# A graph layer on one core: engine steps of four tiles instead of two, windows of 12 tiles, a gather ring of 24

## The chip, the core and the metric

The kernel runs on one core of one Trainium2 chip. The time is device microseconds of one execution; the runs before the change have a median of 1564.63 us. The engines are PE (TensorE, matmuls), DVE (VectorE), ACT (ScalarE), POOL (GpSimd) and SP (SyncE, which here only issues DMAs).

## What is computed

One message-passing layer over 6250 nodes of 256 features and 106250 edges of 64 features, sorted by destination, followed by two layer norms:

```python
ei = jnp.concatenate([x[src], edge_attr], axis=-1)
core = jnp.maximum(ei @ W1 + b1, 0.0) @ W2 + b2
gate = jax.nn.sigmoid(ei @ Wg + bg)
msg = gate * core
agg = jax.ops.segment_sum(msg, dst, num_segments=x.shape[0])
out = agg + x
out = (out - mu) * jax.lax.rsqrt(var + EPS) * gamma + beta
x = _layernorm(x + out, axis=-1)
```

## The kernel before

It has three stages.

**The node table.** The node half of both input products, x @ [W1 | Wg] plus bias, is computed once per node: 49 tiles of 128 nodes, six matmuls of 512 columns each (L483), since every fp32 operand is split in a high and a low fp32r part and three of the four products are kept. DVE adds the bias into one of eight output buffers (L631), and SP stores the tile to DRAM (L289). Before its first store SP issues, in this order, the weights (L243 to L250), the destinations by group in grp_i (L252 to L256: 103 rows of 1024 and one row in two pieces), the index tables, the constants, two copies of b2 (L263), and the start of the node sums (L268). At tiles 10, 12 and 24 DVE also works out from grp_i the lowest and highest destination of each group (L604 to L621), which give each group a window of 128 nodes and the number of passes, one here. SP loads x in seven chunks of seven tiles (L283), ACT makes their high part (L356) and POOL, for all but the first, their low part (L230).

**The edge stage.** 832 tiles of 128 edges. POOL gathers the table rows of each tile's sources with one indirect DMA a tile (gather, L769 and L782) into a ring of 16 tiles. A step, on all engines, is a pair of tiles, k, and 4 pairs are a group; there are 104 groups and 416 pairs. For a pair:

- PE transposes the gathered half for the hidden layer into ps_h (transpose_gathered, L499; two pairs at a time, so one block of eight transposes for four tiles) and adds the edge features' share (front, L512), then adds the edge features' share of the gate into ps_g (L519), which ACT has seeded with the other gathered half (seed_gate, L367).
- ACT takes the relu to h_hi (L394), DVE the remainder h_lo (L663).
- PE multiplies by W2 into ps_c (core, L532), which ACT has seeded with b2 (seed_core, L370).
- ACT takes the sigmoid (L404), DVE multiplies it with ps_c to msg (message, L638), ACT splits off m_hi (msg_high, L374) and DVE m_lo (msg_low, L642).
- DVE builds sel, a 0/1 matrix from edge to node of the window (L669), and PE sums the messages of the group in one PSUM bank with it (segment, L547). After the last pair of a group ACT copies the bank (copy_sum, L382), and POOL adds it to the node sums in DRAM with an indirect DMA (add_sum, L795).
- SP loads the edge features half a group at a time (L304); DVE splits them (ea_high L650, ea_low L654).

The order of the steps on each queue is written out by hand and skewed: PE runs front(k), core(k-1), segment(k-3) (pe_group, L552 on); ACT and DVE have theirs in act_group (L384) and dve_group (L657). ps_h, ps_g and ps_c have two banks each, one for even and one for odd pairs. A gather waits until the pair that used its slots a ring ago has been read (L775). The gathers can begin once the whole table is stored.

**The norms.** When the last add has landed, SP loads the sums in 17 chunks (L319), and DVE, ACT and POOL apply both norms. The change does not touch this stage.

Of the kernel before, what the change touches and what calls it, by code (L numbers as in the profile page):

```python
# [22 lines left out]
I32 = mybir.dt.int32  # L23
# [7 lines left out]
TPG = 8  # L31
PPG = TPG // 2
GROUPS = -(-E // (TPG * P))
TILES = GROUPS * TPG
PAIRS = GROUPS * PPG
GE = TPG * P
HALF = GE // 2
# [9 lines left out]
SLOTS = 2 * TPG  # L47
USES = TILES // SLOTS
# [4 lines left out]
def gnn_program(nc, xT, x, src_t, dst_t, dst, eaT, w1, b1, w2, b2, wg, bg, gamma, beta, ident_d, iota_d, out):  # L53
    assert NT == XC * XCHUNKS and 0 < NREST <= P
    node_table = nc.dram_tensor("node_table", (N, 2 * H), F32).ap()
    node_sum = nc.dram_tensor("node_sum", (SUM_ROWS, H), F32).ap()
    with ExitStack() as ctx:
# [6 lines left out]
        bank = [ctx.enter_context(nc.psum_tensor(f"bank{i}", [P, 512], F32)) for i in range(8)]  # L64

        ps_h = [bank[i][:, :].rearrange("p (c e) -> p c e", c=2) for i in (0, 1)]
        ps_g = [bank[i][:, :].rearrange("p (t f) -> p t f", t=2) for i in (2, 3)]
        ps_c = [bank[i][:, :].rearrange("p (t f) -> p t f", t=2) for i in (4, 5)]
        ps_sum = bank[6][:, 0:H]
        ps_misc = bank[7]  # L70
# [16 lines left out]
        b2_b = sb("b2_b", [P, 2, H])  # L87
# [10 lines left out]
        grp_i = sb("grp_i", [GROUPS, GE], I32)  # L98
        grp_min = sb("grp_min", [GROUPS, 1])
        grp_max = sb("grp_max", [GROUPS, 1])  # L100
        grp_span = sb("grp_span", [GROUPS, 1])
        grp_diag = sb("grp_diag", [GROUPS, 2, GROUPS])
        win_base = sb("win_base", [P, GROUPS])
        win_clip = sb("win_clip", [P, GROUPS])
        sum_idx = sb("sum_idx", [P, GROUPS], I32)
# [5 lines left out]
        ea_raw = sb("ea_raw", [DE, 2, HALF])  # L111
        ea_st = sb("ea_st", [P, PPG, 2 * P], F32R)
        h_hi = sb("h_hi", [P, 2, 2, 2 * P], F32R)
        h_lo = sb("h_lo", [P, 2, 2, 2 * P], F32R)
        gate = sb("gate", [P, 2, 2, H])
        msg = sb("msg", [P, 2, 2, H])
        m_hi = sb("m_hi", [P, 2, 2, H], F32R)
        m_lo = sb("m_lo", [P, 2, 2, H], F32R)
        sel = sb("sel", [P, PPG, 2, WIN], F32R)
        win_sum = sb("win_sum", [P, H])  # L120
# [20 lines left out]
        gat = sb("gat", [P, SLOTS, 2 * H])  # L141
# [27 lines left out]
        gathered = [sem(f"gathered{i}") for i in range(SLOTS)]  # L169
# [32 lines left out]
        C_LOADS = 5  # L202
# [38 lines left out]
        def _(sp):  # L241
# [10 lines left out]
            sp.dma_start(grp_i[0:GROUPS - 1, :], dst[0:(GROUPS - 1) * GE].rearrange("(g e) -> g e", e=GE)).then_inc(indices_loaded, 16)  # L252
            rest = E - (GROUPS - 1) * GE
            sp.dma_start(grp_i[GROUPS - 1:GROUPS, 0:rest], dst[(GROUPS - 1) * GE:E][None, :]).then_inc(indices_loaded, 16)  # L254

            sp.dma_start(grp_i[GROUPS - 1:GROUPS, rest:GE], dst[E - (GE - rest):E][None, :]).then_inc(indices_loaded, 16)  # L256
# [5 lines left out]
            for t in range(2):  # L262
                sp.dma_start(b2_b[:, t, :], b2[None, :].to_broadcast([P, H])).then_inc(consts_loaded, 16)  # L263
# [32 lines left out]
            with sp.Fori(0, more + 1) as ps:  # L296
                pass_start(sp, ps)
                for h in range(2):
                    sp.dma_start(ea_raw[:, h, :], eaT[0, :, h * HALF:(h + 1) * HALF]).then_inc(ea_loaded[h], 16)
                with sp.Fori(1, GROUPS) as g:  # L300
                    for h in range(2):

                        sp.wait_ge(ea_lo_done, (ps * GROUPS + g) * PPG + (2 * h + 2 - PPG))
# [581 lines left out]
```

## Time and profile before

| | us |
|---|---|
| median of 3 runs | 1564.63 (1564.02 to 1566.09) |
| the profiled execution | 1566.01 |
| its span in the trace | 1564.2 |
| PE busy in the span | 1422.5 (91%) |
| DVE busy | 1311.8 (84%) |
| ACT busy | 1191.4 (76%) |
| POOL busy | 1140.2 (73%) |

The span runs from the first to the last instruction in the trace; the execution's own time is taken outside it and is 1.8 us longer. Busy time is an average over the three stages, so the stages are read one by one: the node table up to about 106 us, the edge stage up to about 1466 us, then the norms. In rows of the profile an arrow points from what is read to what is written, and "idle" or a bracket names what ended the wait before an instruction.

### The profile page before, as it was taken

What the parts mean: (1) busy time and instruction counts of PE and PEld (TensorE: products, weight loads), DVE (VectorE), ACT (ScalarE), POOL (GpSimd) and SP (SyncE); (2) the same over time, 40 slices, a digit from 0 to 9 for tenths busy, and PEclk for the clock granted to TensorE, in tenths of its full rate; (3) what the DMA queues carried; (4) which work ended last, traced back from release to release, by engine and by line L of the source; (5) the groups of instructions that cost most, each with busy time, mean ns of one, the idle gap of its engine ahead of it and who ended that gap; (6) DMA issues with size and microseconds to landing.
All of it is one profiled execution on the core that took longest, in us unless ns stands there. A gap on an engine that the chain in (4) does not pass through costs nothing.

```text
span 1564.2 us, 39580 instructions
## 1 busy us (share of the span) xinstructions
PE 1422.5 (91%) x11948; PEld 1404.8 (90%) x11948; DVE 1311.8 (84%) x2847; ACT 1191.4 (76%) x2330; POOL 1140.2 (73%) x980
## 2 busy tenths in 40 slices
PE   4969999999999999999999999999999999999300
PEld 3749999999999999999999999999999999999300
DVE  2538888888888888888888888888888888888697
ACT  1118888888888888888888888888888888888466
POOL 1437777777777777777777777777777777777464
PEclk9979999999999999999999999999999999999655
DMA  6977777777777777777777777777777777777563
GB/s 228 334 238 200 196 193 188 192 194 191 194 193 193 194 193 192 193 194 194 193 193 194 194 192 194 194 193 194 194 193 192 194 193 192 192 192 192 178 202 119
DMA packets 117599, 307.61 MB, mean 197 GB/s; under 512 B 20518, under 2 KB 36347, under 8 KB 117453
## 3 DMA queue, kind: packets, MB, share of 16 engines
q0 software_dynamic: 81536, 231.80, 56.7%
q1 hardware_dynamic: 35741, 75.22, 14.5%
q10 hardware_dynamic: 288, 0.26, 0.1%
q14 instruction: 28, 0.23, 0.1%
q8 instruction: 6, 0.10, 0.0%
HBM read 274.21 MB, written 39.39 MB: 200 GB/s over the span
## 4 chain that ended last, share of the span: by engine, by line
PE 89%; DVE 6%; DMA 2%; SPq 2%; ACT 1%; issue 0%; POOL 0%; ACTq 0%; POOLq 0%; DVEq 0%
PE bank L532 38%; PE bank L512 14%; PE bank L519 13%; PE bank L547 13%; PE bank L499 8%; PE bank L483 3%; DVE n_bn L718 2%; DVE n_nm L746 2%; DMA node_table<-n_sum 1%; DVE n_sum L756 1%; SPq L254 0%; DVE n_mv L728 0%; ACT n_sum L448 0%; DMA gat<-node_table,src_idx 0%; SPq L261 0%
## 5 line engine op out<-in xcount | busy, mean ns | idle before, releaser
L782 POOL DMA_INDIRECT gat<-node_table,src_idx x832 | 887.1, 1066 | 273.5 <-issue 252.6
L532 PE MATMUL bank<-w_hi,h_lo 128*128 128x256 f32 x1664 | 471.7, 283 | 0.0
L532 PE MATMUL bank<-w_lo,h_hi 128*128 128x256 f32 x1664 | 471.6, 283 | 0.0
L532 PE MATMUL bank<-w_hi,h_hi 128*128 128x256 f32 x1664 | 471.6, 283 | 0.0
L394 ACT ACTIVATE h_hi<-bank 128x512 fp32r<-128x512 f32 x416 | 248.5, 597 | 227.2 <-PE bank L512 227.2
L663 DVE SCALAR_TENSOR_TENSOR h_lo<-bank,h_hi 128x512 fp32r<-128x512 f32 x416 | 287.9, 692 | 155.4 <-ACT h_hi L394 149.1
L532 PEld LDWEIGHTS bank<-w_hi,h_lo 128*128 128x128 f32 x1664 | 320.1, 192 | 0.0
L532 PEld LDWEIGHTS bank<-w_lo,h_hi 128*128 128x128 f32 x1664 | 319.8, 192 | 0.0
L532 PEld LDWEIGHTS bank<-w_hi,h_hi 128*128 128x128 f32 x1664 | 319.7, 192 | 0.0
L642 DVE TENSOR_TENSOR m_lo<-msg,m_hi 128x512 fp32r<-128x512 f32 x416 | 281.7, 677 | 1.4 <-ACT m_hi L374 1.4
L638 DVE TENSOR_TENSOR msg<-bank,gate 128x512 f32<-128x512 f32 x416 | 281.3, 676 | 1.5 <-PE bank L532 1.5
L374 ACT ACTIVATE m_hi<-msg 128x512 fp32r<-128x512 f32 x416 | 259.3, 623 | 2.2 <-DVE msg L638 2.2
L367 ACT ACTIVATE bank<-gat 128x512 f32<-128x512 f32 x416 | 251.1, 604 | 0.0
L370 ACT ACTIVATE bank<-b_b 128x512 f32<-128x512 f32 x416 | 250.7, 603 | 0.0
L404 ACT ACTIVATE gate<-bank 128x512 f32<-128x512 f32 x416 | 245.3, 590 | 0.3 <-PE bank L519 0.3
L512 PE MATMUL bank<-ea_st,we_hi 128*128 128x256 f32 x832 | 231.7, 301 | 0.0
L547 PE MATMUL bank<-m_hi,sel 128*128 128x256 f32 x832 | 217.7, 283 | 1.4 <-DVE m_lo L642 1.3
L519 PE MATMUL bank<-we_hi,ea_st 128*128 128x256 f32 x832 | 218.0, 284 | 0.7 <-ACT bank L367 0.7
L547 PE MATMUL bank<-m_lo,sel 128*128 128x256 f32 x832 | 218.0, 284 | 0.0
L519 PE MATMUL bank<-we_lo,ea_st 128*128 128x256 f32 x832 | 217.6, 283 | 0.0
L512 PE MATMUL bank<-ea_st,we_lo 128*128 128x256 f32 x832 | 216.7, 282 | 0.0
L795 POOL DMA_INDIRECT node_sum<-win_sum,sum_idx x104 | 169.3, 1628 | 47.7 <-ACT bank L367 26.5
(66 smaller groups left out, 2271.4 us busy)
## 6 DMA issues: line engine op xcount, KB each, us to landing
ea_raw<-in_eaT SPq DMA_DIRECT2D x208, 128.0 KB
gat<-node_table,src_idx POOLq DMA_INDIRECT x832, 3.8
node_table<-n_sum SPq DMA_DIRECT2D x48, 256.0 KB, 6.9
n_x<-in_x SPq DMA_DIRECT2D x16, 384.0 KB, 3.7
n_sum<-node_sum SPq DMA_DIRECT2D x16, 384.0 KB, 3.9
out<-n_sum SPq DMA_DIRECT2D x16, 384.0 KB, 2.4
x_raw<-in_xT SPq DMA_DIRECT2D x6, 896.0 KB, 10.2
node_sum<-in_x SPq DMA_DIRECT2D x6, 896.0 KB
```

Of the source, the lines that this page charges most:

```text
L367: nc.scalar.activation(ps_g[j % 2], gat[:, t:t + 2, H:], ACT.Copy).then_inc(g_seeded, 1)
L370: nc.scalar.activation(ps_c[j % 2], b2_b[:], ACT.Copy).then_inc(c_seeded, 1)
L374: nc.scalar.activation(m_hi[:, p], msg[:, p], ACT.Copy).then_inc(mhi_done, 1)
L394: nc.scalar.activation(h_hi[:, p], ps_h[p], ACT.Relu).then_inc(hhi_done, 1)
L512: mm = nc.tensor.matmul(ps_h[p][:, c, :], w[:, c * P:(c + 1) * P], ea, start=False, stop=(c == 1 and w is we_lo), skip_group_check=True)
L519: mm = nc.tensor.matmul(ps_g[p][:, t, :], ea[:, t * P:(t + 1) * P], w[:, H:], start=False, stop=(w is we_lo), skip_group_check=True)
L532: mm = nc.tensor.matmul(ps_c[p][:, t, :], a[:, p, c, t * P:(t + 1) * P], b[:, c, :], start=False, stop=(t == 1 and i == len(terms) - 1), s ...
L547: mm = nc.tensor.matmul(ps_sum, sel[:, j, t, :], m[:, p, t, :], start=(j == 0 and t == 0 and m is m_hi), stop=(j == PPG - 1 and t == 1 and ...
L638: nc.vector.tensor_tensor(msg[:, p], ps_c[p], gate[:, p], ALU.mult).then_inc(msg_done, 1)
L642: nc.vector.tensor_tensor(m_lo[:, p], msg[:, p], m_hi[:, p].bitcast(F32), ALU.subtract).then_inc(mlo_done, 1)
L663: nc.vector.scalar_tensor_tensor(out=h_lo[:, p], in0=ps_h[p], scalar=0.0, in1=h_hi[:, p].bitcast(F32), op0=ALU.max, op1=ALU.subtract).then ...
L782: nc.gpsimd.indirect_dma_start(gat[:, slot, :], None, node_table, bass.IndirectOffsetOnAxis(ap=src_idx[:, col:col + 1], axis=0)).then_inc( ...
```

## The change

The step of all engines becomes a quad of four tiles (208 quads). Each of ps_h, ps_g and ps_c is now one buffer of two banks, and ACT's and DVE's operations on them are 1024 columns wide in place of 512; msg, m_hi and m_lo have one buffer each, h_hi, h_lo, gate and sel two. A group of the segment sum has 12 tiles, three quads, so that there are 70 windows, the last of a single quad; win_sum has two buffers. The ring has six quads, 24 tiles, with one semaphore for the four gathers of a quad. SP loads the edge features of three quads with one DMA. grp_i is loaded as 69 rows of 1536 and a last row that repeats the last window's 266 destinations; b2 is copied four times.

The orders on the queues change with it: PE runs transposes(q), segment(q-3), front(q), core(q-1); ACT seed_core(q-1), relu(q), the window copy in every third cycle, m_hi(q-2), sigmoid(q), seed_gate(q+1); DVE message(q-2), the high edge features of q+1, sel(q-2), the low ones, h_lo(q), m_lo(q-2). POOL gathers quad o once quad o-6 has been read and adds window g behind the gather of quad 11 + 3g.

The core of the diff:

```diff
+TPQ = 4
+QPG = 3
+QE = TPQ * P
+TPG = TPQ * QPG
+WE = TPG * P
+GE = QE
+QUADS = GROUPS = -(-E // QE)
+TILES = QUADS * TPQ
+WINS = -(-QUADS // QPG)
+RING = 2 * QPG
+BLOCKS = QUADS // RING
+TAIL = QUADS - BLOCKS * RING
+USES = [-(-(QUADS - s) // RING) for s in range(RING)]
...
+        ps_hb, ps_gb, ps_cb = ps("ps_hb", 2), ps("ps_gb", 2), ps("ps_cb", 2)
+        ps_sb, ps_mb = ps("ps_sb", 1), ps("ps_mb", 1)
+        ps_h = ps_hb[:].rearrange("p a (c e) -> p a c e", c=2)
+        ps_g = ps_gb[:].rearrange("p a (t f) -> p (a t) f", t=2)
+        ps_c = ps_cb[:].rearrange("p a (t f) -> p (a t) f", t=2)
+        ps_sum = ps_sb[:, 0, 0:H]
...
+        ea_raw = sb("ea_raw", [DE, 2, QPG, QE])
+        ea_st = sb("ea_st", [P, 2, QE], F32R)
+        h_hi = sb("h_hi", [P, 2, 2, 2, 2 * P], F32R)
+        h_lo = sb("h_lo", [P, 2, 2, 2, 2 * P], F32R)
+        gate = sb("gate", [P, 2, TPQ, H])
+        msg = sb("msg", [P, TPQ, H])
+        m_hi = sb("m_hi", [P, TPQ, H], F32R)
+        m_lo = sb("m_lo", [P, TPQ, H], F32R)
+        sel = sb("sel", [P, 2, TPQ, WIN], F32R)
+        win_sum = sb("win_sum", [P, 2, H])
...
+        gat = sb("gat", [P, RING, TPQ, 2 * H])
...
+            full = (WINS - 1) * WE
+            sp.dma_start(grp_i[0:WINS - 1, :], dst[0:full].rearrange("(g e) -> g e", e=WE)).then_inc(indices_loaded, 16)
+            rest = E - full
+            reps = WE // rest
+            sp.dma_start(grp_i[WINS - 1:WINS, 0:reps * rest].rearrange("o (r e) -> o r e", e=rest),
+                         dst[full:E][None, None, :].to_broadcast([1, reps, rest])).then_inc(indices_loaded, 16)
+
+            sp.dma_start(grp_i[WINS - 1:WINS, reps * rest:WE],
+                         dst[full:full + WE - reps * rest][None, :]).then_inc(indices_loaded, 16)
...
+            for t in range(TPQ):
...
+                def load_ea(g, h, n=QPG):
+
+                    sp.dma_start(ea_raw[:, h, 0:n],
+                                 eaT[bass.ds(g * QPG, n)].rearrange("q d e -> d q e")).then_inc(ea_loaded[h], 16)
+
+                def load_next(g, h, n=QPG):
+
+                    sp.wait_ge(ea_lo_done, ps * QUADS + (g - 1) * QPG)
+                    load_ea(g, h, n)
...
+            def seed_core(q, first=False):
+                if not first:
+
+                    act.wait_ge(msg_done, q)
...
+            def act_cycle(ps, b, i, n=2 * RING, last=False):
+
+                q = ps * QUADS + (b * RING + i)
+                if n >= 1:
+                    seed_core(q - 1, first=n == 1)
+                act.wait_ge(h_ready, q + 1)
+                if n >= 2:
+
+                    act.wait_ge(core_ready, q - 1)
+                nc.scalar.activation(h_hi[:, i % 2], ps_h, ACT.Relu).then_inc(hhi_done, 1)
+                if n >= RING - 1 and i % QPG == QPG - 1:
+
+                    copy_sum(q - QPG, ps * WINS + (b * 2 + i // QPG - 1), (i // QPG + 1) % 2, first=n < RING + QPG)
+                if n >= 2:
+                    msg_high(q - 2, first=n == 2)
+                act.wait_ge(g_ready, q + 1)
+                if n >= 2:
+
+                    act.wait_ge(msg_done, q - 1)
+                nc.scalar.activation(gate[:, i % 2], ps_g, ACT.Sigmoid).then_inc(gate_done, 1)
+                if not last:
+
+                    act.wait_ge(gate_done, q + 1)
+                    seed_gate(ps, b, i + 1)
...
+            def pe_cycle(ps, b, i, n=RING):
+
+                q = ps * QUADS + (b * RING + i)
+                transpose_gathered(ps, b, i, q, first=n == 0)
+                if n >= 3:
+                    segment(q - 3, (i + 1) % 2, ps * WINS + (b * 2 + (i // QPG - 1)), i % QPG, first=n == 3)
+                front(q, i % 2)
+                if n >= 1:
+                    core(q - 1, (i + 1) % 2)
...
+                segment(q - 3, (QUADS - 3) % 2, gc - 1, 1)
+                core(q - 1, (QUADS - 1) % 2)
+                segment(q - 2, (QUADS - 2) % 2, gc - 1, 2)
+                segment(q - 1, (QUADS - 1) % 2, gc, 0, last=True)
...
+            def message(q, p, first=False):
+
+                dve.wait_ge(core_ready, q + 1)
+                dve.wait_ge(gate_done, q + 1)
+                if not first:
+
+                    dve.wait_ge(mlo_done, q)
...
+            def dve_cycle(ps, b, i, n=RING, last=False):
+
+                o = b * RING + i
+                q, p = ps * QUADS + o, i % 2
+                if n >= 2:
+                    message(q - 2, p, first=n == 2)
+                if not last:
+                    h, j = (i + 1) // QPG % 2, (i + 1) % QPG
+                    g = ps * (WINS // 2) + (b if i + 1 < RING else b + 1)
+                    ea_high(q + 1, 1 - p, g, h, j, first=n == 0)
+                if n >= 2:
+                    select(q - 2, p, dst_rel[:, bass.ds(o * TPQ - 2 * TPQ, TPQ)], first=n <= 3)
+                if not last:
+                    ea_low(q + 1, 1 - p, h, j)
+                hidden_low(q, p)
+                if n >= 2:
+                    msg_low(q - 2)
...
+            def gather(ps, o):
+                i, use = o % RING, o // RING
+                if use > 0:
+
+                    pool.wait_ge(h_ready, ps * QUADS + (o - RING + 1))
+                    pool.wait_ge(g_seeded, ps * QUADS + (o - RING + 1))
+
+                    pool.wait_ge(gathered[i], ps * (64 * USES[i]) + 64 * use)
                     waited()
-                for t in range(2 * j, 2 * j + 2):
-                    col, slot = g * TPG + t, odd * TPG + t
+                for t in range(TPQ):
+                    col = o * TPQ + t
                     nc.gpsimd.indirect_dma_start(
-                        gat[:, slot, :], None, node_table,
-                        bass.IndirectOffsetOnAxis(ap=src_idx[:, col:col + 1], axis=0)).then_inc(gathered[slot], 16)
+                        gat[:, i, t, :], None, node_table,
+                        bass.IndirectOffsetOnAxis(ap=src_idx[:, col:col + 1], axis=0)).then_inc(gathered[i], 16)
 
             def add_sum(ps, g):
...
+                for o in range(QUADS):
+                    gather(ps, o)
+                    if o >= RING + 5 and (o - RING - 5) % QPG == 0:
+                        add_sum(ps, (o - RING - 5) // QPG)
+                for g in range((QUADS - RING - 6) // QPG + 1, WINS):
+                    add_sum(ps, g)
```

## Rows read from the trace of the kernel before

**Rows 1.** The page: busy time of the engines; the chain that ended last, by engine.

```profile
PE 1422.5 (91%) x11948; PEld 1404.8 (90%) x11948; DVE 1311.8 (84%) x2847; ACT 1191.4 (76%) x2330; POOL 1140.2 (73%) x980
...
PE 89%; DVE 6%; DMA 2%; SPq 2%; ACT 1%; issue 0%; POOL 0%; ACTq 0%; POOLq 0%; DVEq 0%
```

**Rows 2.** Busy time by stretch, 800 to 1000: busy us (instructions), clock, DMA share, GB/s.

```profile
800.00:1000.00 200.00, 200.00 (x1738) 200.00 (x1737) 175.99 (x373) 166.05 (x326) 157.64 (x140) 1.00 0.73 192
```

**Rows 3.** Timeline of PE: start us, us, line, operation, count; two stretches.

```profile
126.59 0.28 PE L547 MATMUL bank<-m_lo,sel 128*128 128x256 f32 x1
126.71 0.80 PE L499 MATMUL bank<-ident_r,gat 128*128 128x128 f32 x8
127.35 0.35 PE L512 MATMUL bank<-ea_st,we_hi 128*128 128x256 f32 x1
...
1449.67 0.79 PE L499 MATMUL bank<-ident_r,gat 128*128 128x128 f32 x8
```

**Rows 4.** Groups by line and shape: count, busy us, mean ns, idle before.

```profile
L642 DVE TENSOR_TENSOR m_lo<-msg,m_hi 128x512 fp32r<-128x512 f32 x416 | 281.7, 677 | 1.4 <-ACT m_hi L374 1.4
...
L591 DVE TENSOR_TENSOR wtab_lo<-wtab_raw,wtab_hi 128x1024 fp32r<-128x1024 f32 x1 | 1.2, 1225 | 8.9 <-ACT wtab_hi L347 8.9
...
L347 ACT ACTIVATE wtab_hi<-wtab_raw 128x1024 fp32r<-128x1024 f32 x1 | 1.1, 1056 | 6.1 <-DMA wtab_raw<-in_wg 6.1
```

**Rows 5.** Timeline of SP's DMA queue at the start: start us, us in issue.

```profile
8.14 0.37 SPq L252 DMA_DIRECT2D grp_i<-in_dst  x1
8.56 7.34 SPq L254 DMA_DIRECT2D grp_i<-in_dst  x1
...
19.06 3.92 SPq L261 DMA_DIRECT2D iota_part<-in_iota_d  x1
23.02 2.48 SPq L263 DMA_DIRECT2D b_b<-in_b  x2
...
27.87 1.31 SPq L289 DMA_DIRECT2D node_table<-n_sum  x2
```

**Rows 6.** Busy time by stretch, 20 to 24: last two columns DMA share and GB/s.

```profile
20.00:24.00 4.00, 4.00 (x19) 3.22 (x18) 1.93 (x3) 0.00 (x0) 0.24 (x1) 1.00 0.15 47
```

**Rows 7.** Timeline of DVE and then the chain of waits, in the node table stage.

```profile
37.87 1.29 DVE L631 TENSOR_TENSOR n_sum<-bank,bias_tab 128x512 f32<-128x512 f32 x2 [8.89 <-DMA node_table<-n_sum]
...
44.01 1.21 DVE L606 TENSOR_REDUCE grp_max<-grp_i 104x1 f32<-104x1024 int32 x1
...
47.84 8.66 PE bank L483 x36
```

**Rows 8.** Timeline of the first gathers, the first transposes and ScalarE's first step.

```profile
108.05 1.01 POOL L782 DMA_INDIRECT gat<-node_table,src_idx  x1 [0.30 <-issue]
...
110.62 0.95 POOL L782 DMA_INDIRECT gat<-node_table,src_idx  x1 [0.30 <-issue]
...
112.07 0.50 PE L499 MATMUL bank<-ident_r,gat 128*128 128x128 f32 x2 [1.44 <-DMA gat<-node_table,src_idx]
112.09 1.28 ACT L367 ACT_TABLE_LOAD   x1 [29.88 <-DMA gat<-node_table,src_idx]
```

**Rows 9.** Chain of waits at the end of the edge stage: start us, us, what.

```profile
1460.30 0.73 PE bank L547 x4
...
1461.13 0.39 ACT win_sum L382
...
1462.29 3.81 DMA node_sum<-win_sum,sum_idx
```

**Rows 10.** The page's groups for GpSimd, then its timeline beside VectorE's.

```profile
L782 POOL DMA_INDIRECT gat<-node_table,src_idx x832 | 887.1, 1066 | 273.5 <-issue 252.6
...
L795 POOL DMA_INDIRECT node_sum<-win_sum,sum_idx x104 | 169.3, 1628 | 47.7 <-ACT bank L367 26.5
...
801.11 0.68 DVE L642 TENSOR_TENSOR m_lo<-msg,m_hi 128x512 fp32r<-128x512 f32 x1
...
801.29 1.33 POOL L782 DMA_INDIRECT gat<-node_table,src_idx  x1 [0.30 <-issue]
```

More of the change, by code:

```diff
@@ L62, in sem, with ps @@
             return ctx.enter_context(nc.semaphore(name))
[L64 to L70, printed above, removed]
+        def ps(name, banks):
+            return ctx.enter_context(nc.psum_tensor(name, [P, banks, 512], F32))
+        ps_hb, ps_gb, ps_cb = ps("ps_hb", 2), ps("ps_gb", 2), ps("ps_cb", 2)
[4 more added lines that the diff above has]
+        ps_sum = ps_sb[:, 0, 0:H]
+        ps_misc = ps_mb[:, 0, :]
         ident = sb("ident", [P, P])
@@ new lines, in front @@
+            def front(q, p):
+                pe.wait_ge(ea_lo_done, q + 1)
+                for half in range(2):
+                    ea = ea_st[:, p, half * 2 * P:(half + 1) * 2 * P]
+                    for c in range(2):
+                        for w in (we_hi, we_lo):
+                            mm = nc.tensor.matmul(ps_h[:, half, c, :], w[:, c * P:(c + 1) * P], ea, start=False,
+                                                  stop=(c == 1 and w is we_lo), skip_group_check=True)
+                mm.then_inc(h_ready, 1)
+                pe.wait_ge(g_seeded, q + 1)
+                for t in range(TPQ):
+                    for w in (we_hi, we_lo):
+                        mm = nc.tensor.matmul(ps_g[:, t, :], ea_st[:, p, t * P:(t + 1) * P], w[:, H:],
@@ new lines, in message, with msg_low @@
+            def message(q, p, first=False):
+                dve.wait_ge(core_ready, q + 1)
+                dve.wait_ge(gate_done, q + 1)
+                if not first:
+                    dve.wait_ge(mlo_done, q)
+                nc.vector.tensor_tensor(msg[:], ps_c, gate[:, p], ALU.mult).then_inc(msg_done, 1)
+            def msg_low(q):
+                dve.wait_ge(mhi_done, q + 1)
+                nc.vector.tensor_tensor(m_lo[:], msg[:], m_hi[:].bitcast(F32), ALU.subtract).then_inc(mlo_done, 1)
@@ new lines, in select, with hidden_low @@
+            def select(q, p, rel, first=False):
+                if not first:
+                    dve.wait_ge(seg_done, q - 1)
+                nc.vector.tensor_tensor(sel[:, p], iota_row[:, None, :].to_broadcast([P, TPQ, WIN]),
+                                        rel[:, :, None].to_broadcast([P, TPQ, WIN]), ALU.is_equal).then_inc(sel_ready, 1)
+            def hidden_low(q, p):
+                dve.wait_ge(hhi_done, q + 1)
+                nc.vector.scalar_tensor_tensor(out=h_lo[:, p], in0=ps_h, scalar=0.0, in1=h_hi[:, p].bitcast(F32),
+                                               op0=ALU.max, op1=ALU.subtract).then_inc(hlo_done, 1)
```

363 lines of the change are left out of this document (123 added, 240 removed).

## The prediction

> **What bounds the kernel now.** I read the page first, for which engine the end hangs on: the chain that ended last is 89% PE, and PE is busy 91% of the span while VectorE has 84% and ScalarE 76% [rows 1]. A share of the span mixes stages, so the busy time by stretch comes next: in the edge stage PE has 200.00 of 200.00 us, at the full clock, VectorE 176, ScalarE 166 [rows 2]. The timeline then says whether that busy PE is also an unstalled one. A 256-column matmul starts every 0.12 us, a block of eight transposes takes 0.64 us (126.71 to 127.35), and two such blocks that lie 205 four-tile steps apart, the third and the last of 208, start at 126.71 and 1449.67: 6.453 us for four tiles [rows 3]. The code gives four tiles 48 matmuls and 8 transposes: 48 x 0.12 + 0.64 = 6.40. So 0.05 us of 6.45 is all that is not matmul work, 11 us over 208 steps, and part of it is the switch from transposes to matmuls, which stays.
>
> **The steady edge stage: 0.** The change keeps the number of matmuls, their shapes and one block of eight transposes for four tiles. It halves the steps of VectorE and ScalarE and doubles their width; both engines have idle time, so their saving is worth nothing while PE is bound, if each wider step still arrives in time. That must be worked out, since ps_h, ps_g and ps_c each lose their second buffer: a step of four tiles now fills both banks. A 1024-column step costs 1.06 us on ScalarE and 1.23 on VectorE; the 512-column two-input steps, select and the low half of the edge features, 0.68, which I also take for the high half [rows 4]. Per cycle of 6.45 us ScalarE then needs 5 x 1.06 and a third of the 0.39 us copy of the window sum [rows 9], 5.4; VectorE 3 x 1.23 + 3 x 0.68 = 5.7. Both fit.
>
> The order on each queue decides the rest. Put 0 at the transposes of quad q, and 0.2 us for a matmul's end to reach the next engine (an estimate: a matmul's row of 0.28 against its 0.12 spacing [rows 3]). PE: transposes to 0.64, segment(q-3) to 1.6, front's h half to 2.56, its gate half to 3.52, core(q-1) to 6.4.
> - Relu 2.8 to 3.8, the window copy in one cycle of three, VectorE's h_lo 3.9 to 5.1. The next transposes, which wait for it, come at 6.45: 1.3 to spare.
> - m_hi 3.8 to 4.9 (5.3 with the copy), m_lo 5.3 to 6.5. segment(q-2) wants it at 7.1: 0.6 to spare, the tightest.
> - core(q-1) ends, message 1.23, the new seed_core 1.06, with hand-overs 2.6. core(q) comes 3.5 after the end of core(q-1) (transposes, segment, front): 0.9 to spare.
> - gate to 6.4 and the next seed_gate to 7.4, wanted at 9.0: 1.6 to spare.
>
> Every wait on PE is met, so PE stays at 6.453 and this term is 0. It cannot go far below: the same matmuls are issued. Above, see the rivals.
>
> **GpSimd's queue: 0.** Its rows add up to 887 + 253 us for the gathers and their issue and 169 + 27 for the window adds, 1336, nearly the whole steady stage of 208 x 6.453 = 1342 [rows 10]. It is full, though it never stops PE. 104 window adds of 1.63 with about 0.3 before each become 70, 34 x 1.93 = 66 us that GpSimd gets back, and the ring of 24 lets it run further ahead. The window add is put after the gather of quad 11 + 3g, whose own wait ends in the cycle that copies window g, so the gathers behind it lose no time. SP's edge loads are now 384 KB for three quads, issued a window (19 us) ahead: off the path.
>
> **The start: -7.** The node table stage has a hole. VectorE waits 8.89 us for the first table store to land, since its eight output buffers are full; PE goes back to back only from 47.84 [rows 7]. The first store is issued at 27.87, as SP's queue was held up: 7.34 us in the DMA behind the load of grp_i, 3.92 in iota_part, 1.22 for each copy of b2, where the grp_i load itself took 0.37 to issue [rows 5]. This is no lack of bandwidth: from 20 to 24 us the DMA share is 0.15, 47 GB/s [rows 6]. The load of grp_i has 103 rows, a prime number that does not divide over 16 engines; the 412 KB trickle on few of them and what SP issues next queues behind. The change makes it 69 rows = 3 x 23. The two ends for this: the hold stays, and the two added copies of b2 cost 2 x 1.22 = 2.4 more; or the hole of 8.89 goes entirely. I take the second, nearest to the idle DMA engines of that stretch, less what is late next: the two reductions of grp_i go from 1024 to 1536 columns, half as long again as 1.21 us [rows 7], 2 x 0.6 = 1.2 us on VectorE between table tiles, and 0.7 (an estimate) for the third chunk of x, which SP issues behind the second store. -8.89 + 1.9 = -7. From there to the last table tile PE runs as before, so the gain is kept.
>
> The page "DMA: Bandwidth & Descriptors" of the Trainium skill, section "Why a DMA increments its semaphore by 16 and not by 1", says that a DMA is spread over the largest number of engines up to 16 that divides its slowest dimension. By that rule 103 rows sit on one engine and 69 on three, and the hold would shrink to about a third rather than stay; the 0.15 of DMA share agrees.
>
> **The fill: +2.** The first pair began when its second tile had landed, 112.07, 4.0 us after its gather was issued at 108.05; a quad needs the fourth, issued at 110.62, so 114.6 [rows 8]. From there by hand: the table load of 1.28 us to 115.9 [rows 8], seed 117.0, relu to 118.6, the second table load and the sigmoid to 120.9, the second seed to 121.9, seed_core(0) to 122.9, front(1) on PE to 123.7, core(0) to 126.6. There the third quad's transposes start, against 126.71 in the old kernel [rows 3], but 12 core and 4 segment matmuls that the old one had behind it, 1.9 us, are still to come. Ends: 1.3, and 3.9 if the whole 2.6 us of delay and half of ScalarE's longer steps stay.
>
> **The drain: +2.9.** From the last transposes at 1449.67 to the end of the last segment step at 1461.03 [rows 3, 9] less 0.16 of pipeline, PE needed 11.2 us for 9.3 of work (72 matmuls, 8 transposes): 1.9 idle. After the change core(207) waits for message(206) and its seed, 2.6 less segment(205)'s 0.96 = 1.6, and the last segment waits for message, m_hi, m_lo of a whole quad, 1.23 + 1.06 + 1.23 and 0.5 of hand-overs, less segment(206)'s 0.96, = 3.1: 4.7 idle. The tail behind it, copy and a window add of 3.81 us to its landing [rows 9], stays. Ends: 2 and 4. The norm stage is not touched.
>
> **Sum.** 0 - 7 + 2 + 2.9 = -2.1 us. The profiled execution took 1566.01 us for a span of 1564.2; the runs shown have a median of 1564.63, so it stands 1.4 us above them. Carried over to the median: 1562.5.
>
> **Rivals.**
> A. As worked out, 1562.5, between 1558 and 1567. I call under 1561.5 faster and over 1567.8 slower (0.2%, about what a measurement can tell from no change).
> B. Faster: the whole 8.89 us hole goes without the 1.9, the fill costs 1.3, the drain 2: -5.6, 1559. For it: DMA is idle there. Against: the third chunk of x becomes the next wait.
> C. The hold on SP's queue stays, as if 69 rows were no better than 103. +2.4 + 1.2 + 2 + 2.9 = +8.5, 1573. For it: the added b2 copies stand in that very queue. Against: fewer and longer rows that divide by three.
> D. A new stall on PE in each cycle, m_lo before segment(q-2). It decides once m_lo is later than my hand-laid time by 0.6 us; 0.2 us beyond that costs 208 x 0.2 = 42 us, about 1604. For it: every PSUM buffer is now single. Against: the slack above, and that three other waits have more.
> E. GpSimd becomes the bound. A gather of 0.95 us with 0.30 before it [rows 8] took 1.33 when VectorE's m_lo, started 0.18 us before it, was still running [rows 10], and m_lo lasts 1.23 now. Four gathers 4 x 1.25, a third of an add, 0.64, and a full m_lo, 1.23, are 6.9 of 6.45: +0.45 x 208 = 94, 1656, if each m_lo catches a gather whole. Against: a gather waits only for what is left of the m_lo that it meets, and between the ends of two m_lo, 6.45 us apart, five gathers of 1.25 find room where four are needed. The page "SBUF — State Buffer" of the Trainium skill, section "Who interferes with whom", speaks for E: a VectorE instruction with two SBUF inputs and a GpSimd one that reads SBUF share a port, held for the whole instruction. The 1.33 agrees.
> That the change does nothing at all is excluded: steps, windows and loads all differ in the diff.
>
> **How the numbers follow.** A 0.69 (faster 0.25, same 0.38, slower 0.06), B 0.09, C 0.12, D 0.06, E 0.04. Faster 0.25 + 0.09 = 0.34, same 0.38, slower 0.28. The range takes A, B and C with their ends, 1556.5 to 1573.5, and leaves out D and E and the outermost ends.
>
> **What would show it.** SP's DMA after the grp_i load issued in well under 7 us, the first table store near 20 us, and no 8.89 us wait on VectorE. PE 200.00 of 200.00 in the edge stage and transposes 6.45 us apart. The first quad's transposes 2.6 us later against the first gather. A PE wait for m_lo, seed_core or h_lo would put D in its place, one for gathers E; a first store still near 28 us, C.

## The result, and the profile after

The changed kernel takes 1555.07 us (median of 4 runs, 1553.95 to 1556.54) against 1565.14 for the kernel before in the same session: a ratio of 0.9936 [0.9919, 0.9954], 10 us faster. The forecast was no change, 1562.5, within 1556.5 and 1573.5; the time lies below its low end. The profiled execution took 1554.21 us for a span of 1551.7, 12.5 less than the span before.

The busy line of the page, and the edge stage by stretch, answer to [rows 1, 2]:

```profile
PE 1409.4 (91%) x11948; PEld 1391.7 (90%) x11948; DVE 1218.0 (78%) x1600; ACT 1124.3 (72%) x1256; POOL 1041.2 (67%) x946
```

```profile
core 0: us, PE busy (x) PEld busy (x) DVE busy (x) ACT busy (x) POOL busy (x), PEclk, DMA share, GB/s
800.00:1000.00 200.00, 200.00 (x1751) 200.00 (x1751) 162.72 (x188) 157.72 (x167) 144.48 (x136) 1.00 0.70 190
```

PE is still busy in all of the 200 us, at the same clock, and yet it gets through 1751 matmuls where it did 1738 [rows 2]. An engine that was busy without a gap has become 0.8% faster. The timeline of PE, its transposes in the fill and for the last quad, gives the period without the error of cut edges:

```profile
119.44 0.86 PE L519 MATMUL ps_hb<-ident_r,gat 128*128 128x128 f32 x8 [0.83 <-DMA gat<-node_table,src_idx]
124.95 0.81 PE L519 MATMUL ps_hb<-ident_r,gat 128*128 128x128 f32 x8
...
1430.59 0.80 PE L519 MATMUL ps_hb<-ident_r,gat 128*128 128x128 f32 x8
```

(1430.59 - 124.95) / 204 = 6.400 us a quad, against 6.453 [rows 3]. Over 205 quads that is 10.9 us. The matmuls stand closer: in the chain of waits before, a block of core for two tiles, 12 matmuls, takes 1.44 us, 0.120 each; after, a block for four tiles, 24 matmuls, takes 2.86 (shown with the drain below), 0.119 each.

```profile
1341.77 1.44 PE bank L532 x12
```

The start: SP's queue, then VectorE, then the chain of waits, for [rows 5, 7].

```profile
8.31 0.81 SPq L263 DMA_DIRECT2D grp_i<-in_dst  x1
...
11.96 6.17 SPq L274 DMA_DIRECT2D b_b<-in_b  x4
...
20.49 2.52 SPq L300 DMA_DIRECT2D node_table<-n_sum  x2
```

```profile
30.58 1.34 DVE L645 TENSOR_TENSOR n_sum<-ps_hb,bias_tab 128x512 f32<-128x512 f32 x2 [1.64 <-DMA node_table<-n_sum]
...
35.33 1.74 DVE L620 TENSOR_REDUCE grp_max<-grp_i 70x1 f32<-70x1536 int32 x1
37.10 2.02 DVE L622 TENSOR_TENSOR grp_span<-grp_max,grp_min 70x1 f32<-70x1 f32 x1
```

```profile
40.33 8.63 PE ps_hb L506 x36
```

The DMA behind the grp_i load is issued in 0.81 us where it took 7.34, the first store comes at 20.49 instead of 27.87, VectorE's hole is 1.64 instead of 8.89, and PE runs back to back from 40.33 instead of 47.84. The first gather, one ahead of the first that [rows 8] shows, moves from 106.59 to 99.06:

```profile
106.59 1.15 POOL L782 DMA_INDIRECT gat<-node_table,src_idx  x1 [20.26 <-DMA node_table<-n_sum]
```

```profile
99.06 1.15 POOL L809 DMA_INDIRECT gat<-node_table,src_idx  x1 [20.26 <-issue]
```

The last of VectorE's rows, grp_span, subtracts 70 elements and takes 2.02 us. It ends at 39.12, when GpSimd ends the low part of a chunk of x, at 39.11:

```profile
35.08 4.03 POOL L237 TENSOR_TENSOR x_lo<-x_raw,x_hi 128x1792 fp32r<-128x1792 f32 x1 [14.72 <-ACT x_hi L376]
```

In the kernel before grp_span took 1.35 and ended at 46.61, that x_lo at 46.59. All 16 profiled executions of whole kernels have one small VectorE step that ends with this x_lo, within 0.1 us. That GpSimd holds VectorE there is read from these ends; no experiment tests it.

The drain, in the chain of waits (start, length, piece):

```profile
1434.30 2.86 PE ps_cb L549 x24
1437.16 0.02 issue
1437.18 1.24 DVE msg L655
1438.42 0.02 issue
1438.44 1.04 ACT ps_cb L393
1439.48 0.04 issue
1439.52 3.11 PE ps_cb L549 x24
1442.63 0.96 PE ps_sb L563 x8
...
1443.99 1.05 ACT m_hi L400
1445.05 0.02 issue
1445.07 1.24 DVE m_lo L659
1446.30 0.14 issue
1446.44 2.06 PE ps_sb L563 x8
```

The two waits are those that the prediction set out: the last core waits for message and seed, the last segment for message, m_hi and m_lo. That segment takes 2.06 us for eight matmuls that need 0.96; by stretch (PE's busy time and count, its granted clock, the DMA share, GB/s):

```profile
1434.00:1446.00 12.00, 8.20 (x67) 1.00 0.00 0
1446.40:1448.40 2.00, 1.96 (x8) 0.50 0.53 66
```

PE had been idle for 2.8 us in front of it, and the granted clock was 0.50 there, the lower of its two levels (1.2 and 2.4 GHz).

**Where the time went**, in the two profiled executions: first gather -7.53; from it to the third four-tile transposes 20.38 us against 20.12, +0.26; from there to the last transposes 1311.15 against 1322.96, -11.81 (10.9 of it the shorter period, 0.9 the first cycle, which has no segment); from there to the end 121.09 against 114.53, +6.56. Together -12.5, the whole difference. All but one part is near the prediction. So the question is why PE, with the same matmuls, needs 0.053 us less for four tiles.

### The profile page after: what moved, and what is told of

Read it like the earlier page. It is cut to its first block, busy times and chain, and to the rows that moved or that the text cites. A ratio compares the mean times of both kernels' runs of the same rounds, so it can differ in the third digit from the quotient of the medians.

```text
span 1551.7 us, 33609 instructions
## 1 busy us (share of the span) xinstructions
PE 1409.4 (91%) x11948; PEld 1391.7 (90%) x11948; DVE 1218.0 (78%) x1600; ACT 1124.3 (72%) x1256; POOL 1041.2 (67%) x946
## 4 chain that ended last, share of the span: by engine, by line
PE 89%; DVE 6%; DMA 3%; ACT 1%; POOL 1%; issue 1%; SPq 0%; ACTq 0%; POOLq 0%; DVEq 0%
PE ps_cb L549 38%; PE ps_sb L563 14%; PE ps_hb L531 13%; PE ps_gb L538 13%; PE ps_hb L519 8%; PE ps_hb L506 4%; DVE n_bn L747 2%; DVE n_nm L775 2%; DMA node_table<-n_sum 1%; DVE n_sum L785 1%; POOL gat L809 1%; DMA x_raw<-in_xT 1%; DVE n_mv L757 0%; DMA gat<-node_table,src_idx 0%; ACT n_sum L471 0%
## 5 line engine op out<-in xcount | busy, mean ns | idle before, releaser
L549 PE MATMUL ps_cb<-w_hi,h_hi 128*128 128x256 f32 x1664 | 469.1, 282 | 1.4 <-ACT ps_cb L393 1.4
L549 PE MATMUL ps_cb<-w_hi,h_lo 128*128 128x256 f32 x1664 | 469.2, 282 | 0.0
L549 PE MATMUL ps_cb<-w_lo,h_hi 128*128 128x256 f32 x1664 | 468.6, 282 | 0.0
L685 DVE SCALAR_TENSOR_TENSOR h_lo<-ps_hb,h_hi 128x1024 fp32r<-128x1024 f32 x208 | 254.8, 1225 | 157.4 <-ACT h_hi L419 157.4
L655 DVE TENSOR_TENSOR msg<-ps_cb,gate 128x1024 f32<-128x1024 f32 x208 | 254.8, 1225 | 92.7 <-PE ps_cb L549 92.7
L549 PEld LDWEIGHTS ps_cb<-w_hi,h_hi 128*128 128x128 f32 x1664 | 313.4, 188 | 1.6 <-ACT ps_cb L393 1.6
L549 PEld LDWEIGHTS ps_cb<-w_hi,h_lo 128*128 128x128 f32 x1664 | 313.5, 188 | 0.0
L549 PEld LDWEIGHTS ps_cb<-w_lo,h_hi 128*128 128x128 f32 x1664 | 313.4, 188 | 0.0
L659 DVE TENSOR_TENSOR m_lo<-msg,m_hi 128x1024 fp32r<-128x1024 f32 x208 | 253.8, 1220 | 2.0 <-ACT m_hi L400 2.0
L563 PE MATMUL ps_sb<-m_hi,sel 128*128 128x256 f32 x832 | 221.8, 299 | 2.9 <-DVE m_lo L659 2.9
```

The costliest lines, as they stand in the source:

```text
L549: mm = nc.tensor.matmul(ps_c[:, t, :], a[:, p, t // 2, c, (t % 2) * P:(t % 2 + 1) * P], b[:, c, :], start=False, stop=(t % 2 == 1 and n == ...
L563: mm = nc.tensor.matmul(ps_sum, sel[:, p, t, :], m[:, t, :], start=(j == 0 and t == 0 and m is m_hi), stop=((j == QPG - 1 or last) and t = ...
L655: nc.vector.tensor_tensor(msg[:], ps_c, gate[:, p], ALU.mult).then_inc(msg_done, 1)
L659: nc.vector.tensor_tensor(m_lo[:], msg[:], m_hi[:].bitcast(F32), ALU.subtract).then_inc(mlo_done, 1)
L685: nc.vector.scalar_tensor_tensor(out=h_lo[:, p], in0=ps_h, scalar=0.0, in1=h_hi[:, p].bitcast(F32), op0=ALU.max, op1=ALU.subtract).then_in ...
```

## Experiments

All times are medians of runs beside the kernel before (1564.8 to 1565.8 in each set). "Count" is the number of PE's matmuls between 800 and 1000 us, 1738 before, 1751 after; the period is taken between starts of transposes in the trace. Rows of a stretch show PE's busy time and count, its granted clock, the DMA share and GB/s.

**1. PE's order in the changed kernel.** The segment goes behind the front:

```diff
-                if n >= 3:
-                    segment(q - 3, ...)
                 front(q, i % 2)
+                if n >= 3:
+                    segment(q - 3, ...)
```

> The changed kernel with the segment product moved behind the two front products (transposes, front, segment, core). Its steady period of one quad was 6.400 us against 6.453 us before, with no wait of the PE in either; what differs is the space from one matmul to the next, 0.1186 against 0.120 us. Theory 'order' (what stands behind the transposes sets the spacing): with the front behind them again the period goes back to 6.45 us or some value between, 1560 to 1566 us. Theory 'syncs' (half as many waits and signals in PE's stream): the period stays 6.40, 1555 us. Theory 'steps' (wider ACT and DVE operations disturb PE's reads less): 6.40, 1555 us. In all of them m_hi waits for the segment 1.9 us longer, which may add a PE wait for the gate seed of up to 0.5 us a quad.

1557.52 us, count 1749, period 6.413, PE busy in all of the 200 us.

Order moves the period, but by a quarter of the difference only.

**2. PE's order in the kernel before.**

```diff
-                    if not first or j >= 3:
-                        segment(k - 3, ...)
+                    if j % 2 == 1:
+                        for d in (1, 0):
+                            if not first or j - d >= 3:
+                                segment(k - 3 - d, ...)
```

> The kernel before with the segment products of two pairs side by side at the end of each four tiles; waits, signals and ACT and DVE steps are as they were. Theory 'order' (block lengths or their sequence): the period of four tiles moves away from 6.453 us, toward 6.40. Theories 'syncs' and 'steps': it stays at 6.453 us where PE does not wait, 1565 us; a PE wait for the gate seed of up to 0.4 us per four tiles may come on top (up to 85 us), and then only the spacing inside the blocks tells.

1794.18 us: PE waits for win_sum (47.7 us), for h_lo (44.5) and longer in gaps that the trace puts down to nothing. Where a block runs on, its matmuls are 0.120 apart again after some ten. By itself it settles little.

**3. The waits and signals.**

```diff
+                for t in range(TPQ):
+                    if t % 2 == 0:
+                        pe.wait_ge(c_seeded, q + 1)
+                        pe.wait_ge(hlo_done, q + 1)
...
+                    if t == 1:
+                        mm.then_inc(extra, 1)
```

(in the core, whose two waits stood ahead of the loop; likewise in the other blocks.)

> The changed kernel with the waits and signals of the kernel before put back into PE's stream: each block waits again in its middle for what has already come, and a spare semaphore is raised there. Theory 'syncs': the period goes back from 6.400 to 6.453 us, 1566 us (11 us more). Theories 'order' and 'steps': 6.400 us, 1555 us.

1555.38 us, count 1751, period 6.400. "Syncs" is out: the spacing is the same matmul for matmul, within 1 to 2 ns.

**4. The start alone, in the kernel before.**

```diff
-            sp.dma_start(grp_i[0:GROUPS - 1, :], ...)
+            for a, z in ((0, 96), (96, GROUPS - 1)):
+                sp.dma_start(grp_i[a:z, :], ...)
```

> The kernel before with the load of the group indices split in 96 and 7 rows in place of 103, and nothing else: the start term alone. If the start is worth what the table phase shows (7.5 us) and it all reaches the end: 1557.5 us. If later work is what sets the end (a store, a gather): 1565 us.

1557.51 us, ratio 0.9952 [0.9934, 0.997]. SP's queue and the first store:

```profile
7.90 0.88 SPq L253 DMA_DIRECT2D grp_i<-in_dst  x2
8.82 0.22 SPq L255 DMA_DIRECT2D grp_i<-in_dst  x1
...
18.40 1.97 SPq L290 DMA_DIRECT2D node_table<-n_sum  x2
```

VectorE waits for no store any more. The first gather is issued at 96.32, 10.3 us earlier, and the medians differ by 8.3. The start term holds, and an edit of two lines (and of the counts that wait for these loads) would have had it in the old kernel.

**5 to 7. ACT and DVE steps, PE's loop, PE's blocks.**

```diff
-                nc.scalar.activation(ps_c, b2_b[:], ACT.Copy).then_inc(c_seeded, 1)
+                nc.scalar.activation(ps_c[:, 0:2], b2_b[:, 0:2], ACT.Copy)
+                nc.scalar.activation(ps_c[:, 2:4], b2_b[:, 2:4], ACT.Copy).then_inc(c_seeded, 1)
```

(all eight steps that PE's blocks hang on, the edge features and sel apart.)

> The changed kernel with every ACT and DVE step on h, gate, message and seed made as two operations of one bank each, as before the change (the signal on the second); PE's program is untouched. Theory 'steps' (the operations of one bank disturb PE's reads or writes, 0.120 us a matmul instead of 0.1186): the period goes to 6.453 us, 1566 us. Theory 'order' (PE's own sequence of blocks of eight and twenty-four matmuls sets it): 6.400 us where PE doesn't wait, 1555 us; ACT has about 0.6 us a quad to spare for its five added starts, and if that is too little a wait of PE shows in the trace at the block that waits, apart from the spacing.

1556.28 us, count 1753, period 6.400: "steps" is out.

```diff
-                with pe.Fori(1, GROUPS // 2) as half:
+                with pe.Fori(1, GROUPS // 4) as two:
+                    for half in range(2):
```

> The kernel before with PE's loop unrolled to 32 tiles a turn in place of 16 (the changed one has 24), nothing else. Theory 'loop' (the turn of PE's loop, or its length, sets the spacing): the period of four tiles leaves 6.453 us, toward 6.40, 1555 to 1560 us. Theories 'order' and 'steps': 6.453 us, 1565 us.

1564.97 us, count 1738: the loop is out.

In the third run the changed kernel's pe_cycle takes front, core and segment of tiles 0 and 1, then of 2 and 3.

> The changed kernel with PE's blocks cut to pairs and taken in the order of the kernel before (front, core, segment of the first two tiles, then of the second two); ACT and DVE steps stay four tiles wide. They then wait for the second front, and PE for them, by estimate 1 to 3 us a quad: 1750 to 2200 us. What counts is the space of matmuls inside the blocks that wait for nothing. Theory 'order': a flat 0.120 us there. Theory 'steps': a mean of 0.1186 us, uneven from one to the next (0.112 to 0.122), as in the changed kernel.

2696.84 us, count 939. PE is busy in 153.97 of the 200 us, its granted clock falls to 0.78 in the mean, and no block is left to read the spacing from. Undecided.

**8. A try at the rest of the hole.** The four loads of b2 are issued behind stores 31 to 34, with a semaphore of their own.

> The changed kernel with the four loads of b2 (6.17 us of SP's queue ahead of the first table store) issued behind table stores 31 to 34. The wait of DVE for a store's slot that is left, 1.64 us, should go: 1553.4 us against 1555.1; no difference if the small statistics steps, which come next, or the gathers set the table's end.

1559.78 us (1553.07 to 1563.16), ratio 0.996 [0.9946, 0.9974]: no gain. The first store goes out at 18.37, 2.1 us earlier, yet VectorE still waits for stores (us, times, longest):

```profile
DVE n_sum L647 <- DMA node_table<-n_sum: 2.9, 2, 2.2
```

So the b2 loads are not what is left of the hole; its cause is open. Behind it VectorE loses 3.3 us more: casting ident takes 3.56 us in place of 0.22. It starts behind GpSimd's x_lo and ends with it, at 35.32 and 35.23.

```profile
31.21 4.02 POOL L238 TENSOR_TENSOR x_lo<-x_raw,x_hi 128x1792 fp32r<-128x1792 f32 x1 [11.15 <-PE ps_hb L508]
31.76 3.56 DVE L618 CAST ident_r<-ident 128x128 fp32r<-128x128 f32 x1
```

**9 and 10. PE alone.** Two kernels in which PE runs the edge matmuls on constant buffers, no other engine at work, in loops that differ in order; the first with the changed kernel's buffers, the second with those of the kernel before. They leave out the node table, the messages and the norms. T stands for transposes, S segment, Fh and G the two halves of front, C core.

```python
T(p), S(1 - p), Fh(p), G(p), C(1 - p)                     # loop 1: order of the changed kernel
T(p), Fh(p, (0,)), G(p, lo), C(p, lo), S(p, lo), ...      # loop 2: order of the kernel before
```

> PE alone: twelve loops of ten turns of eight tiles, each with the 56 matmuls of four tiles (8 transposes, 8 + 8 front, 24 core, 8 segment) in another order, with the addresses and shapes of the changed kernel, no wait, and no other engine at work; the node table, messages and norms are left out, and the output is x copied. Theory 'order' (PE's spacing follows from its own sequence): the first loop, in the order of the changed kernel (transposes, segment, front, core), takes 6.400 us per four tiles and the second, in the order of the kernel before (transposes, then front, core, segment by pairs, twice), 6.453; the third (transposes, front, segment, core, as in the run with the segment moved) 6.413. If other engines or the gathers take part: all three the same, or not these numbers. The other loops look for which change of order does it: fronts by halves; segments side by side; core ahead of segment; transposes by pairs; no transposes (then a flat 0.120 us a matmul if transposes alone loosen the spacing); core alone; transposes in two places; core right behind the transposes; segment in two parts.

> PE alone again, now with the buffers, banks and pair indices of the kernel before: ten loops of five turns of sixteen tiles, in ten orders, no waits, no other engine at work; the node table, messages and norms are left out and the output is x copied. In the loops with the buffers of the changed kernel, the order of before (fronts, core, segment by pairs) took 6.403 us per four tiles and not 6.453. Theory 'PE alone' (which of the buffers, banks and lags of the kernel before PE meets decides): the first loop, before's very program, takes 6.453 us with a flat 0.120 us a matmul. Theory 'other engines' (its 0.120 us needs ACT, DVE or the gathers): it takes about 6.40 us here too. The second loop (before's buffers, the changed kernel's order) says by the first theory which of the two it follows: 6.40 if the order, 6.45 if the buffers.

With the changed kernel's buffers the first three loops take 6.403, 6.403 and 6.414 us, those with all 56 matmuls between 6.398 and 6.486, so order does matter there. With the buffers of before, the eight loops with one block of transposes all take 6.453 or 6.454, the changed kernel's order among them. 100 us of loops 1 and 2 of each:

```profile
200.00:300.00 100.00, 100.00 (x878) 1.00 0.00 0
330.00:430.00 100.00, 100.00 (x877) 1.00 0.00 0
```

```profile
201.00:301.00 100.00, 100.00 (x871) 1.00 0.00 0
332.00:432.00 100.00, 100.00 (x871) 1.00 0.00 0
```

So no other engine, no order and no step is needed for the old period: the buffers are enough. My theory of the order fell here. The buffers' shapes differ, and so do their addresses. A place is here an address within a partition modulo 256 bytes. The weights lie at 160, and the operands that the edge stage writes at 160 before and at 32 after; the sizes of the declared buffers, each rounded up to 32 bytes, give the same distances, 0 and 128. That is an accident: with 70 windows for 104 groups, grp_diag and the three tables of windows behind it shrink by 640 bytes, while the other changes of size ahead of the operands are multiples of 256; so the operands move by 128 modulo 256.

**11 to 13. The address.**

> PE alone, in the order of the changed kernel, sixteen loops of ten turns of eight tiles: between loops the operands that the edge stage writes (edge features, hidden, messages, selections) move on by 32 bytes within each SBUF partition, while the weights and the gathered rows stay. The weights' addresses are 160 modulo 512; the moving operands' are 416 in the kernel before (256 away from the weights') and 288 in the changed one. Theory 'address' (PE loses time where the two operands that it reads at once lie a whole 256 bytes apart): loops 5 and 13, at 416 and 160, take 6.453 us per four tiles with a flat 0.120 us a matmul, the first loop (288) takes 6.400, and the others lie at or below 6.45. Theory 'not address' (the split into buffers, or their parity): all sixteen alike. The node table, messages and norms are left out; the output is x copied.

All operands that the edge stage writes move together; the weights and the gathered rows stay. Loops 1 to 9, at 32, 64, 96, 128, 160, 192, 224, 0 and again 32:

```profile
199.00:299.00 100.00, 100.00 (x878) 1.00 0.00 0
329.00:429.00 100.00, 100.00 (x873) 1.00 0.00 0
459.00:559.00 100.00, 100.00 (x882) 1.00 0.00 0
589.00:689.00 100.00, 100.00 (x887) 1.00 0.00 0
717.00:817.00 100.00, 100.00 (x869) 1.00 0.00 0
848.00:948.00 100.00, 100.00 (x880) 1.00 0.00 0
978.00:1078.00 100.00, 100.00 (x886) 1.00 0.00 0
1106.00:1206.00 100.00, 100.00 (x876) 1.00 0.00 0
1236.00:1336.00 100.00, 100.00 (x878) 1.00 0.00 0
```

Periods 6.403, 6.443, 6.373, 6.340, 6.454, 6.387, 6.340, 6.413, then the same eight again. The worst place, 160, is that of the weights and of the kernel before; two places, 128 and 224, are better than the changed kernel's.

The operands of the two whole kernels, moved by 128 bytes; 384 unused bytes behind them keep the place of all that follows:

```diff
+        pad_lo = sb("pad_lo", [P, 32])
         ea_raw = sb("ea_raw", ...)
...
+        pad_hi = sb("pad_hi", [P, 96])
         win_sum = sb("win_sum", ...)
```

> The kernel before with 128 unused bytes a partition put ahead of the edge-stage buffers, and 384 behind them, so that every buffer behind keeps its place modulo 512; no instruction changes. Theory 'address': the period of four tiles goes from 6.453 to 6.400 us, 205 x 0.053 = 11 us: 1554 us. Theory 'not address': 1565 us.

1554.78 us, ratio 0.9934 [0.9917, 0.9951], period 6.403:

```profile
800.00:1000.00 200.00, 200.00 (x1751) 1.00 0.73 195
```

> The changed kernel with the same 128 bytes of padding, which put its edge-stage buffers at 416 modulo 512, where those of the kernel before lie. Theory 'address': the period goes from 6.400 to 6.453 us and the time to 1566 us, so that the change as such would be worth nothing beside its start. Theory 'not address': 1555 us.

1566.44 us, ratio 1.001 [1.0, 1.0019], period 6.453:

```profile
800.00:1000.00 200.00, 200.00 (x1738) 1.00 0.71 188
```

128 unused bytes make the old kernel as fast as the changed one, with the hole at its start still there, and undo the change's gain.

**14. Which operand.**

> PE alone, order of the changed kernel, 36 loops of four turns of eight tiles: from the best place of the sweep (all edge-stage operands at 128 modulo 256, weights at 160, 6.340 us) one operand alone is moved through the other seven places 32 bytes apart: the edge features, the hidden rows, the selections, the messages, the gathered rows. If two operands read together must differ, each class has its own bad place and the blocks that read it go to 0.120 us a matmul there (hidden at 160: the core's 24 matmuls, by 0.05 us at most); if one block's place sets the pace of all the blocks, any of them at 160 brings 6.45. The node table, messages and norms are left out; the output is x copied.

From 6.333 us with all at 128. Blocks are timed from their first matmul to the first of the next block. Moving the hidden rows alone changes the core's 24 matmuls: 2.80 us at 128, 2.88 at 64, 2.87 at 160 (periods 6.417 and 6.420). Moving the edge features alone changes the front's gate half: 0.91 us at 96, 0.96 at 160 (6.320 and 6.373). Selections, messages and gathered rows give 6.321 to 6.358. Each class acts mainly on the blocks that read it; no single one brings 6.453. That only equal places hurt is not so: for the hidden rows 64 is as bad as 160.

**15 to 18. The best places, and pairs against quads.**

> The changed kernel with 96 unused bytes ahead of its edge-stage buffers, which puts them at 128 modulo 256, the place that gave 6.340 us per four tiles with PE alone. If PE still sets the pace: 205 x 0.060 = 12.4 us less than the changed kernel, 1542.7 us. If another engine is the next bound at 6.40 us, little: 1550 to 1555 us, and a wait of PE for it shows.

> The kernel before, pairs and all, with the group indices loaded in 96 and 7 rows and its edge-stage buffers moved by 224 bytes to 128 modulo 256: the start term and the address without the change itself. If both add up: 1565 - 7.5 - 205 x 0.113 = 1534 us. If its ACT or DVE steps, narrower than the changed kernel's, become the bound: up to 1557 us, with a wait of PE.

1542.99 us (period 6.340) and 1537.78 us (6.350), ratios 0.9854 [0.9838, 0.9871] and 0.983 [0.9814, 0.9846]. PE waits for nothing in either steady stage, with a count of 1769 and 1765; of the first:

```profile
800.00:1000.00 200.00, 200.00 (x1769) 1.00 0.72 195
```

> The kernel before with the group indices loaded in 96 and 7 rows and each class of operands at its own best place of the class sweep, modulo 256: edge features 96 (0.013 us per four tiles less than at 128), messages 64 (0.012), gathered rows 32 (0.006), hidden and selections 128. If the three add up: 6.350 - 0.031 = 6.319 us, 205 x 0.031 = 6.4 less than with all at 128, 1531.5 us. If a gain at one place is lost at the next block: 1538 us.

> The changed kernel with the same places. If the gains add up: 6.340 - 0.031 = 6.309 us, 1536.6 us; else 1543 us. Beside the pairs in the same places it says what four-tile steps and windows of 12 tiles are worth with the start and the addresses alike: by the fill and the drain, some 6 us more than the pairs.

1538.31 us (6.347) and 1542.57 us (6.340): the gains of the class sweep don't add up. In the changed kernel the segment's eight matmuls fall from 1.020 to 0.990 us, but the core's 24 rise from 2.804 to 2.829, though their own operands kept their places. The old pairs with the start mended and the buffers moved are the fastest of all runs, and 27 us under the kernel before.

## Why the prediction missed

**The steady edge stage: 0** is the step that failed, in the sentence "It cannot go far below: the same matmuls are issued". It took the 0.12 us from one matmul to the next [rows 3] as the price of a matmul. It was the price at one place in memory: 0.120 at 160 modulo 256, 0.1187 in the changed kernel, 0.117 at 128. Experiments 9 to 13 show it, with other engines and without, by a pad alone. The term is -10.9. That the new period, 6.400, equals the prediction's 48 x 0.12 + 0.64 = 6.40 is chance: the spacing fell, and what is not matmul work stayed (48 x 0.1187 + 0.63 = 6.33, and 0.07 for the first matmul behind the transposes, 0.19 from the next). The rest of the step held: PE waits for nothing in the steady stage, and the slack laid out by hand was enough.

**GpSimd's queue: 0** held; POOL's share fell from 73% to 67% and PE waits for no gather once the ring runs.

**The start: -7** measured -7.5, with what was late next partly another thing: the hole kept 1.64 us, the reductions rose to 1.7 as worked out, and grp_span took 2.02 beside GpSimd's x_lo. So close an agreement is in part luck: over the profiled executions of the changed kernel, and of experiments 1, 3, 5, 13, 15 and 18 with the same start, the first gather lies between 99.06 and 102.38, so the term between -7.5 and -4.2. The four b2 loads took 6.17 us to issue, not 4 x 1.22, and issuing them later gained nothing (experiment 8). The DMA share of 0.15, which the prediction took from 20 to 24 us, lies behind the hold; in the hold itself it was 1.05 (8 to 12 us) and 0.40 (12 to 16). That bandwidth was not the limit is shown by experiment 4, where the same bytes hold nothing up. The page "DMA: Bandwidth & Descriptors" of the Trainium skill, section "Why a DMA increments its semaphore by 16 and not by 1", spreads a DMA over the largest number of engines up to 16 that divides its slowest dimension; the trace agrees in direction, for 69 rows (0.81 us for the next issue, 7.34 with 103) and for 96 and 7 (0.22, experiment 4). The third of the hold that the prediction took from it would be 2.4 us, and no row shows how many engines carried a load.

**The fill, +2, and the drain, +2.9,** 4.9 together, measured +0.3 - 0.9 + 6.6 = 6.0. Mechanisms and places were right; 24 matmuls, 2.9 us, of the 6.6 are work that the new order leaves behind the last transposes (96 matmuls, 72 before) and that the fill and the first cycle were spared, of which the prediction counted 1.9 in its fill. The drain was mis-sized by the last segment's lower clock, 2.06 - 0.96 = 1.1 us.

**Rivals.** B's 1559 is nearest in time, but for a reason of its own, and its hole did not go whole. C is out (first store at 20.49), D and E are out (PE 200.00 of 200.00).

Without the accident of addresses the prediction would have stood: moved back to 160, the changed kernel takes 1566.44, "no change", inside the range, 3.6 us above the forecast when that is carried over to this set (1564.99 - 2.1). And in equal places, with either start mended, four-tile steps are 4 to 5 us slower than pairs (1542.99 against 1537.78, 1542.57 against 1538.31). Of the 7.3 us between the profiled executions of the first two, 3.15 lie ahead of the first gather (102.35 against 99.20), where executions of one start vary as much; from there on the fill is 0.97 longer, the stretch to the last transposes 3.07 shorter and the rest 6.28 longer. The change as meant gained nothing; its 69 rows and its 128 bytes did.

## What to carry to other kernels

When an engine that never waits gets faster or slower by a per cent with the same instructions, compare the spacing of its instructions, then the addresses of its operands, before looking for a cause in the schedule. Any edit that resizes a small buffer moves all that follow, so a change's effect is measured with the operands put back where they were. A sweep of places over 256 bytes on the busiest engine alone fits in one kernel, and its result was worth 20 us here (1557.51 to 1537.78).

## What the runs showed of the hardware

TensorE's matmul spacing depends on where its operands lie in a partition, by up to 1.8% of the period (6.340 to 6.454 us), and the pattern repeats after 256 bytes. No run moved the weights, so whether an operand's place counts by itself or against that of the weights is open. The page "SBUF — State Buffer" of the Trainium skill, section "Who interferes with whom", gives TensorE two read ports, one for the moving operand and one for weight loads, independent of each other, and says that it never waits on anyone. The runs agree that no other engine slows it: alone it has the period that it has in the whole kernel (6.403 and 6.400 at 32, 6.454 and 6.453 at 160, 6.340 and 6.340 at 128). Whether its two reads are independent they do not settle: with PE alone, moving only the hidden rows, the core's stationary operand, takes its 24 matmuls from 2.80 to 2.88 us, which can be the two reads meeting or the weight load by itself. That equal places of both operands are the only bad ones was not borne out.

At the worst place, in the padded changed kernel, the spacing is rigid, 0.120 us to the nanosecond for whole blocks of core and of front's gate half. In the changed kernel it varies from 0.111 to 0.125 us in a pattern that recurs in every quad; at 128 the core's is 0.116 or 0.117 throughout.
